# Counting shared with ScalarE, earlier gathers, a segment sum interleaved with a second job, and scatters moved into the last stage

**Profiler page.** One profiled execution on the slowest core, in us unless ns is written; L12 is line 12 of the kernel. 1 busy time (PEld: TensorE's weight loads), 2 busy tenths in 40 slices (PEclk: granted clock), 3 DMA queues, 4 the chain that ended last, 5 costly groups with the idle time before them and its releaser, 6 DMA issues. The chain is left out here.

```text
span 5406.8 us, 69857 instructions
## 1 busy us (share of the span) xinstructions
PE 3379.7 (63%) x19705; PEld 2652.6 (49%) x19808; DVE 3852.0 (71%) x11207; ACT 2300.4 (43%) x5320; POOL 3050.1 (56%) x2733
## 2 busy tenths in 40 slices
PE   5788866277712367643267645557999975774543
PEld 1455545177601256533266633335777754664443
DVE  9977768299834467622377767886989864667998
ACT  0344410099800156532123213544666651325776
POOL 8777777345577433257777727765776555550000
PEclk9999977599955689865688867888999997996666
DMA  5566679299858777832367537873555545775564
GB/s 199 151 190 187 190 246 339 76 287 313 256 181 259 252 244 275 272 105 73 97 218 255 179 57 242 281 259 122 181 190 184 176 148 169 245 242 193 204 214 156
DMA packets 684295, 1095.90 MB, mean 203 GB/s; under 512 B 108828, under 2 KB 451919, under 8 KB 677662
## 3 DMA queue, kind: packets, MB, share of 16 engines
q1 hardware_dynamic: 580712, 908.27, 51.5%
q0 software_dynamic: 103200, 183.16, 11.2%
HBM read 664.33 MB, written 439.19 MB: 204 GB/s over the span
## 5 line engine op out<-in xcount | busy, mean ns | idle before, releaser
L2330 PE MATMUL ro_end<-vals,end_mask 128*2 128x128 f32 x1600 | 244.7, 319 | 371.8 <-DVE vals L2194 276.5
L2456 POOL DMA_INDIRECT sc_rows<-layer,node_idx x400 | 393.5, 984 | 124.5 <-issue 121.6
L212 POOL DMA_INDIRECT x_src<-in_x_dram,node_idx x200 | 343.6, 1718 | 81.9 <-issue 59.9
L2330 PEld LDWEIGHTS ro_end<-vals,end_mask 128*2 128x2 f32 x1600 | 148.5, 96 | 458.4 <-DVE vals L2194 288.3
L3062 ACT ACTIVATE tf_hidden<-tf_h_ps,pre_b 128x512 f32<-128x512 f32 x392 | 268.9, 688 | 226.3 <-PE tf_h_ps L3102 210.3
L2356 PE MATMUL ro_acc<-vals,ro_mask 128*126 128x128 f32 x1600 | 246.3, 318 | 188.8 <-ACT ro_square L2288 142.1
L1689 POOL DMA_INDIRECT cap_own<-layer,w_own x200 | 204.5, 1023 | 278.9 <-SPq L1669 226.3
L3114 PE MATMUL tf_o_ps<-pre_w,tf_hidden 128*128 128x128 f32 (+1 forms) x3136 | 358.0, 275 | 0.0
L3114 PEld LDWEIGHTS tf_o_ps<-pre_w,tf_hidden 128*128 128x128 f32 (+1 forms) x3136 | 353.9, 192 | 0.5 <-issue 0.5
L3102 PE MATMUL tf_h_ps<-tf_x_t,pre_w 128*128 128x512 f32 x784 | 347.9, 597 | 9.5 <-ACT tf_hidden L3062 8.3
L2144 POOL TENSOR_TENSOR vals<-ro_both,ro_weight 126x1024 f32<-126x1024 f32 x75 | 145.0, 1934 | 340.5 <-ACT ro_weight L2312 268.7
(11 more groups left out here) (491 smaller groups left out, 10908.3 us busy)
## 6 DMA issues: line engine op xcount, KB each, us to landing
ro_mask<-masks SPq DMA_DIRECT2D x100, 504.0 KB, 4.9
layer<-zeros SPq DMA_DIRECT2D x96, 512.0 KB
si_both<-layer SPq DMA_DIRECT2D x48, 1024.0 KB, 6.1
ro_far<-far SPq DMA_DIRECT2D x75, 512.0 KB, 6.4
ro_both<-both SPq DMA_DIRECT2D x75, 512.0 KB, 6.6
agg<-zeros SPq DMA_DIRECT2D x48, 512.0 KB
mom_x<-in_x_dram SPq DMA_DIRECT2D x48, 512.0 KB, 10.1
mom_agg<-agg SPq DMA_DIRECT2D x48, 512.0 KB, 8.1
```

The lines of the kernel that those rows point to most:

```text
L212: k.nc.gpsimd.indirect_dma_start(out=rows[:, t, :], out_offset=None, in_=k.x, in_offset=bass.IndirectOffsetOnAxis(ap=k.node_idx[:, 0, t:t ...
L2330: mm = nc.tensor.matmul(end_ps[0:2, j, :], k.end_mask[:, t, :], k.vals[:, t, :], start=True, stop=True, skip_group_check=True)
L2456: nc.gpsimd.indirect_dma_start(out=rows[:, g % SC, c * GT + j, :], out_offset=None, in_=k.layer1, in_offset=bass.IndirectOffsetOnAxis(ap=k ...
```

**Old kernel.**

| | us |
|---|---|
| median of 3 runs (lowest to highest) | 5412.33 (5412.08 to 5428.62) |
| profiled execution, its time / its span | 5408.49 / 5406.8 |
| busy: PE, DVE, ACT, POOL | 3379.7, 3852.0, 2300.4, 3050.1 |
| longest gather on GpSimd in the count stage (it starts at 56.11) | 119.55 |
| the three gathers behind it, from 175.97 on | 0.94 each |
| start of the GpSimd work of the rank stage | 186.50 |
| last stage, 5000 to 5100: busy PE, DVE, ACT, POOL | 49.66, 90.78, 74.53, 0.00 |
| first instructions on `ml_` tiles / end | about 4875 / 5406.8 |

**Reference program.**

```python
# layer 0: degrees, norms, weighted sum over the edges
deg = segment_sum(ones, dst, N); dinv = where(deg > 0, rsqrt(deg), 0)
h = segment_sum((x @ W)[src] * (dinv[src] * dinv[dst])[:, None], dst, N) + b
...
# layer 3: mean over neighbours
h_neigh = segment_sum(h[src], dst, num_segments=N)
out = (h_neigh + h) / (deg + 1.0)[:, None]
out = out @ W.T + b
out = out * sigmoid(alpha) + h * (1.0 - sigmoid(alpha))
out = layernorm(out) * gamma + beta
...
x = layernorm(x + out)
```

**Modification.**

1. In the count stage the low one-hots of `dst` are made on ScalarE, as relu(1 - (iota - id)^2); those of `src` stay on VectorE. `FG` goes from 4 to 10 groups of gathers in this stage. 2. In the rank stage the two parts of the rank are kept for all tiles and added once at the end. 3. The segment sum of the last layer is rewritten: TensorE alternates one edge tile with half a node block of the own part, and 36 of 50 groups stay in SBUF and are scattered in the last stage, where ScalarE releases each load of `agg` when enough groups have arrived.

```diff
-FG = 4
+FG = 10
 # count_phase, VectorE
-                    for a in range(2):
-                        each = k.low_col16[:, a, g * GT:(g + 1) * GT].unsqueeze(2).broadcast_to([P, GT, P])
-                        nc.vector.tensor_tensor(hot_low[:, g % 2, a, :, :], ...
+                    each = k.low_col16[:, g * GT:(g + 1) * GT].unsqueeze(2).broadcast_to([P, GT, P])
+                    nc.vector.tensor_tensor(hot_low[:, g % 2, 0, :, :], ...
 # count_phase, ScalarE
+                def gaps(g):
+                    for j in range(GT):
+                        n = g * GT + j
+                        ins = nc.scalar.activation(gap[:, g % 2, j, :], k.iota_row[:, :], ACT.Square,
+                                                   bias=k.low_minus[:, n:n + 1])
+                    ins.then_inc(squared, 1)
+                def lows(g):
+                    if g >= 2:
+                        act.wait_ge(used, (g - 1) * GT)
+                    act.wait_ge(squared, g + 1)
+                    nc.scalar.activation(hot_low[:, g % 2, 1, :, :], gap[:, g % 2, :, :], ACT.Relu, bias=k.ones[:, 0:1],
+                                         scale=-1.0).then_inc(dst_low_made, 1)
+                pipeline(EG, (lows, 1), (gaps, 0))
 # rank_and_sum_phase, VectorE
-                def ranks(n):
-                    ...
-                    nc.vector.tensor_tensor(rank[:, n:n + 1], parts[:, n % 8, 0:1], parts[:, n % 8, 1:2],
-                                            ALU.add).then_inc(s["ranked"], 1)
-                pipeline(T, (hots, 0), (twins, 0), (ranks, 3), (picks, 2), (masks, 2))
+                pipeline(T, (hots, 0), (twins, 0), (picks, 2), (masks, 2))
+                nc.vector.tensor_tensor(rank[:, :], parts[:, 0, :], parts[:, 1, :], ALU.add).then_inc(s["ranked"], 1)
+AR = 36
-def segment_sum_phase(k, order, table, width, index, dest, tag, weigh, project=None, bias=None, beside=None):
+def neighbour_sum_phase(k, order, table, beside, late):
 # SyncE
-                    pipeline(EG, (load, 0), (load_rows, 0), *also("sync"))       # own part: (load, 0), (store, 3)
+                late.load(sp)
+                pipeline(EG, (load, 0), (load_rows, 0), (beside.load, 0), (beside.store, 4))
 # GpSimd
-                    pipeline(EG, (scatter, 0))
-                for g in range(EG - SS, EG):
-                    pool.wait_ge(put[g % SS], stored(g))
+                for g in range(late.early):                                      # 14 groups
+                    pool.wait_ge(s["copied"], (g + 1) * GT)
+                    late.scatter(pool, g)
 # VectorE; needs(2) is late.count, once
-                    pipeline(EG, (masks, 0), *also("vector"))                    # own part: (mix_in, 1), (finish, 2)
+                pipeline(EG, (masks, 0), (needs, 0), (beside.finish, 3), (beside.mix_in, 1))
 # ScalarE
-                    pipeline(EG, (copy, 0), *also("scalar"))                     # own part: (copy, 1)
+                for g in range(EG + 1):
+                    for j in range(GT):
+                        if g < EG:
+                            copy(g * GT + j)
+                        if j % 2 == 0:
+                            beside.copy(g - 1, j // 2)
 # TensorE
-                    pipeline(EG, (sum_up, 0), *also("tensor"))                   # own part: (turn, 1), (product, 1)
+                for g in range(EG + 1):
+                    for j in range(GT):
+                        if g < EG:
+                            sum_up(g * GT + j)
+                        if j % 2 == 0:
+                            beside.turn(g - 1, j // 2)
+                        else:
+                            beside.product(g - 2, j // 2)
 # mean_layer_phase
+                        if what == "agg":
+                            sp.wait_ge(s["ready"], n + 1)
+            @block.gpsimd
+            def _(pool):
+                late.scatter_rest(pool, s["arrived"])
+                def ready(n):                                                    # ScalarE
+                    if n <= NG:
+                        groups = act.value_load(late.needs[0:1, n:n + 1], min_val=1, max_val=EG)
+                        paced(act, k, s["arrived"], groups)
+                        act.sem_inc(s["ready"], 1)
+                for n in range(ML):
+                    ready(n)
-                pipeline(NG + 1, (lambda n: conv.copy(act, n, tail(n)), 0), ...
+                pipeline(NG + 1, (lambda n: ready(n + ML), 0), (lambda n: conv.copy(act, n, tail(n)), 0), ...
```

More of the change, by code:

```diff
@@ L875, in message_sum_phase @@
         clear_semaphores(nc, list(s.values()) + beside.sems + late.sems)
-def segment_sum_phase(k, order, table, width, index, dest, tag, weigh, project=None, bias=None,
-                      beside=None):
-    linear = index is None
+def neighbour_sum_phase(k, order, table, beside, late):
     nc = k.nc
     with ExitStack() as st:
[L888 to L925, removed]
@@ new lines, in neighbour_sum_phase @@
+        rows = k.sb(st, "mean_rows", [P, SS, GT, D])
+        row_b = k.sb(st, "mean_row_b", [P, 2, GT, P])
+        same = k.sb(st, "mean_same", [P, 2, GT, P])
+        cross = k.sb(st, "mean_cross", [P, 2, GT, P])
+        sums, ring = late.sent, late.ring
+        acc = [k.ps(st, f"mean_acc{j}", [P, 512]) for j in range(GT)]
+        names = ["row_ready0", "row_ready1", "masks", "summed", "copied", "rows_in0", "rows_in1", "rows_in2"]
+        s = {x: k.sem(st, f"mean_{x}") for x in names}
+        late.begin(st, "mean")
@@ L950, in _ @@
+                late.load(sp)
+                pipeline(EG, (load, 0), (load_rows, 0), (beside.load, 0), (beside.store, 4))
+                beside.close_sync(sp)
             @block.gpsimd
             def _(pool):
[L952 to L974, removed]
@@ L994, in masks, with needs @@
                                             ALU.is_equal).then_inc(s["masks"], 1)
[L996 to L1004, removed]
-                    pipeline(EG, (masks, 0), *also("vector"))
+                def needs(g):
+                    if g == 2:
+                        late.count(dve)
@@ L1032, in _, with copy @@
-                if beside:
-                    beside.open_scalar(act)
-                if project is None:
-                    pipeline(EG, (copy, 0), *also("scalar"))
-                else:
-                    pipeline(EG, (copy_turned, 1), (copy_projected, 2), (copy, 0), *also("scalar"))
+                def copy(n):
+                    g, j = n // GT, n % GT
+                    if g >= ring and j == 0:
+                        act.wait_ge(k.scattered[(g - ring) % SS], late.stored(g - ring))
+                    act.wait_ge(s["summed"], n + 1)
+                    nc.scalar.activation(sums[:, g % ring, j, :], acc[j][:, 0:D], ACT.Copy).then_inc(s["copied"], 1)
@@ L1080, in _, with sum_up @@
-                if beside:
-                    beside.open_tensor(pe)
-                if project is None:
-                    pipeline(EG, (sum_up, 0), *also("tensor"))
-                else:
-                    pipeline(EG, (turn, 1), (product, 2), (sum_up, 0), *also("tensor"))
-        clear_semaphores(nc, sems + (beside.sems if beside else []))
+                def sum_up(n):
+                    g, j = n // GT, n % GT
+                    if j == 0:
+                        pe.wait_ge(s["masks"], g + 1)
+                        pe.wait_ge(s[f"rows_in{g % SS}"], (g // SS + 1) * 16)
+                    if n >= GT:
+                        pe.wait_ge(s["copied"], n - GT + 1)
+                    mm = nc.tensor.matmul(acc[j][:, 0:D], same[:, g % 2, j, :], rows[:, g % SS, j, :], start=True,
+                                          stop=n == 0)
+                    if n:
+                        before = sums[:, g % ring, j - 1, :] if j else sums[:, (g - 1) % ring, GT - 1, :]
+                        pe.wait_ge(s["copied"], n)
+                        mm = nc.tensor.matmul(acc[j][:, 0:D], cross[:, g % 2, j, :], before, start=False, stop=True)
+                    mm.then_inc(s["summed"], 1)
@@ L1089 @@
+                for g in range(EG + 1):
+                    for j in range(GT):
+                        if g < EG:
[4 more added lines that the diff above has]
+                            beside.product(g - 2, j // 2)
+        clear_semaphores(nc, list(s.values()) + beside.sems + late.sems)
 class Order:
@@ L3122, with __init__ @@
 class OwnPart:
[L3127 to L3128 removed]
+    def __init__(self, k):
         self.k = k
[L3131 to L3132 removed]
         self.w_t, self.bias, self.beta = k.mean_wt, k.mean_bias, k.mean_beta
         self.gamma, self.mix, self.floor = k.mean_gamma, k.mean_mix, k.mean_floor
[L3136 removed]
     def begin(self, st):
         k = self.k
[L3140 to L3147 removed]
+        self.x3, self.part, self.own = (k.sb(st, "op_" + x, [P, 2, NJ, D]) for x in ("x3", "part", "own"))
+        self.turned_sb = k.sb(st, "op_turned_sb", [P, 2, NJ, P])
```

(80 more changed lines are left out.)

120 lines of the change are left out of this document (24 added, 96 removed).

**After the run.** New time over old: 0.9865, so faster.

The changed kernel takes 5345.0 us (5340.13 to 5348.91) against 5414.99 us for the kernel before, measured beside it: a ratio of 0.9865, 95% interval 0.9846 to 0.9885, about 73 us by the ratio. The profiled executions differ by 65.7 us (spans 5406.8 and 5341.1), and the first and last instructions of each stage (by their starts) say where.

A forecast was written before the change was run, and what follows sets the result against it. The prediction took VectorE to bound the count and last stages, GpSimd the rank stage, and waits for copies and id rows to slow the segment sum; 4 + 17 + 73 - 10 = 84 us gave 5328 us, likeliest 5330, range 5290 to 5372.

The forecast's parts named there:

- four terms: Gains of 4 us in the count stage, 17 in the rank stage, 73 in the segment sum; 10 lost in the last.
- the time buys gathers, not a shorter stage: Count stage: VectorE's loop ends about 32 us sooner, but gathers issued behind it leave the stage only about 4 us shorter.
- 28 gathers left behind the loop: Count stage: about 28 of 40 gathers issued after VectorE's loop, at about 1.25 us each, 35 us.
- The other half of the step: Rank stage: 24 tiles without a gather save 0.6 us each, 14 us, since TensorE and VectorE take about 2.05 us.
- 73 us forecast: Segment sum: pace falls from 7.3 to 5.8 us a group, 73 us gained, with no last scatters to wait for.
- its 5.8 us: Segment sum: pace expected per group, with VectorE's own work about 5.1 us and the id rows' landing still in the loop.
- interleaving hides the copies: Segment sum: interleaving hides the own part's copies, for which TensorE waited 57.4 us.
- 10 us lost forecast: Last stage: 144 scatters run beside VectorE's bound; early blocks wait for arrivals at first, 10 us lost.
- The way to a slower kernel: Id rows keep the segment sum's pace and scatters slow VectorE by a tenth over 190 us: about 5430 us; slower 0.03.

**Why the prediction was right, and where two of its terms missed.**

The forecast was 5330 us, within 15 us of the measured 5345.0 us, and the way it went is the way that was forecast. It added four terms, by stage. Two of them missed, with opposite signs: the first two stages gave 12 us more than forecast and the segment sum 28 us less. So that it came this close is partly luck; with the segment sum's miss alone it would have been off by some 28 us, still inside its range.

**Main cause.** The gain has two parts. The larger is the rewritten segment sum, 372.8 to 327.8 us, where TensorE no longer waits 57.4 us for ScalarE's copies of the own part and the id rows set the pace instead. The other is a shorter VectorE loop in the count stage: its low one-hots went from 100 of 673 ns to 50 of 680 ns, and the last high one-hot from 174.5 to 145.7 us, 28.8 us sooner. With the changed kernel but only four groups gathered there, as before, the rank stage started 28.7 us sooner than before the change; the single addition of the ranks took 4.9 us more off the rank stage. With both one-hots put back on VectorE, all else as changed, the last sum of the rank stage comes at 712.9 us, against 678.3 us as changed and 711.1 us before. The last stage gives 9.7 us back.

**Count and rank stages: 21 us forecast, 32.8 us measured.** The step "the time buys gathers, not a shorter stage" rested on 28 gathers left behind the loop. In the profile 16 were left, so the stage also became 19.0 us shorter, and the rank stage 13.8 us shorter. Forecast were 4 and 17 us. How many get out before one is held is not fixed: in eight profiles with this count stage the held gather was the 20th (four times), the 24th, the 34th or none (twice), and the rank stage started between 158.3 and 172.6 us. That alone moves executions of the same count stage by up to 14 us. The forecast's 28 left over would have needed the 12th held, and no profile of the changed count stage has that; it lies near the 13th of the one profile from before the change. The other half of the step stood: a gather moved out of the rank stage saves little. With 4 groups instead of 10 the rank stage takes 519.7 instead of 510.8 us and starts 9.7 us sooner, and the last sum comes at 677.5 instead of 678.3 us. Ten groups of gathers brought nothing in the profiled execution; where none is held (rank start 158.4 us, last sum 665.0 us) they bring 12 us. The single addition of the ranks brings 4 to 10 us in the rank stage, by one profile with the additions put back tile by tile (515.3 us, against 505.2 to 510.8 us).

**Why GpSimd is held.** VectorE being busy is not the cause by itself. With the same 400 one-hots made from a float32 row in PSUM, VectorE was busy until 265 us and all 40 gathers were out by 73.9 us; and in two profiles with the one-hots as changed all 40 were out by about 73 us, 0.94 to 1.14 us each, beside the same full loop. Once gathers fall into step with the loop, the traces show where they get through: every gather of the count stage that took 2.1 us or more and was not held to the end came out 0.2 us after the start of a low one-hot (a `tensor_tensor`) or of a one-hot that reads PSUM, none during the fp16 `tensor_scalar` one-hots from SBUF, which start every 231 ns and take 313 ns each, so that no gap is between them. That is how the form of the instruction bears on it. The Trainium skill, page "SBUF — State Buffer", section "Who interferes with whom", says that VectorE's two-port modes, which `tensor_scalar` can enter, contend with GpSimd for a shared port pair, and that whoever issues first has it for the whole instruction while the other blocks fully. The traces agree that GpSimd is the one that waits; they do not show in which mode VectorE ran. They add that a gather can be held far beyond one instruction: for 71.54 us, over 232 high one-hots and past 28 low ones at which earlier gathers had come out. Why one gather slips through in each group and another never does stays open.

**Segment sum: 73 us forecast, 45 us measured.** This is the term that was mis-sized. The forecast named both waits rightly, TensorE's for the copies and VectorE's for the id rows, and expected the pace to fall from 7.3 to 5.8 us a group. Measured, from the first to the last load of id rows, are (4850.5 - 4502.8) / 49 = 7.1 us before and (4775.9 - 4471.7) / 49 = 6.2 us after: about 10 us of the miss lie in the pace before, which was read too high, and about 20 us in the pace after. TensorE's wait for the copies went, as forecast, and the id rows' landing took its place at once: TensorE's wait for masks in the run of the stage rose from 4.8 to 68.5 us. The forecast gave no sum for its 5.8 us. It set the 72.6 us of mask waits beside the 57.4 us of copies as if both were costs of each group; 67.8 us of them were one wait at the start. With a third buffer and the loads a group earlier the stage took 311.0 us, about 17 us less than as changed (three profiles have 311.0 to 314.5 us, six without this edit 327.8 to 335.2 us). As for the parts of the 45 us, against those six profiles: the interleaving alone undone costs 1 to 8 us, the whole old order 6 to 13 us, and the scatters alone put back 7 to 14 us. That does not add to 45 us. In the old order, but with half blocks handed over and the scatters late, TensorE waited 11.5 us for the copies; before, its waits were the time of two whole copies in each group. So by the traces the smaller hand-over, not the order, took most of the 57.4 us away; the forecast's step "interleaving hides the copies" had the right wait, but holds for at most the last 11.5 us of it. How much of the stage's time the hand-over is worth was not tried by itself, and so the cause of about half of the 45 us is argued and not shown.

**Last stage: 10 us lost forecast, 9.7 us measured.** Right in size and cause. 144 scatters ran beside a stage bound by VectorE at 91% and cost it nothing once it was under way. The loss is at the start: ScalarE's first copy waited 26.6 us, until GpSimd's word of an arrival, where it had waited 20.5 us for TensorE before, a later copy waited for such a word again, and the first store of the output was issued 47.1 us after the first load instead of 37.1 us. With 31 instead of 36 groups left over the first copy waited 21.1 us, for TensorE, the first store came after 37.8 us, and the stage took 520.0 us, as before the change (519.6 us).

**The way to a slower kernel** needed VectorE slowed by a tenth by the scatters. From 4900 to 5100 us VectorE was busy for 91.0% of the time after and 90.7% before, and from its first `ml_res` instruction to its last the stage took 473.0 us after and 473.5 us before: no such thing.

**What to carry to other kernels.**

When work moves out of a loop that fills one engine, look at what is queued behind the loop's end too: 28.8 us less of loop brought the next stage forward by 28.7 us with 16 gathers, all out early, and by 19.0 us with 40, of which 16 were left over. Before counting on the removal of a wait, take its longest single piece off the total: a wait that is one piece at a stage's start says nothing of the pace. When work is deferred into the next stage, defer only so much that the first consumers find theirs done; five groups fewer gave back all of the loss in that stage, and with a third buffer for the transfer that had become the bound the kernel reached 5307.92 us, 0.9806 of the time before.

**What the runs showed of the hardware that was not expected.**

A gather issued by GpSimd took 0.94 us free, 2.15 us in step with a VectorE group of 2.45 us, and once held beyond that stayed held until the loop's end: 71.54 and 119.55 us, 86 to 89 us in four other profiles. Gathers in step came out 0.2 us into a `tensor_tensor` or into a one-hot that read PSUM, and not during fp16 `tensor_scalar` one-hots from SBUF to SBUF. Yet the same count stage with the same data let all 40 gathers out at full pace in two of eight profiles. With one instruction in eight reading PSUM no gather was held for as long as that lasted, in two profiles.
